# One-hots and step masks of a graph sort built eight at a time by packed instructions

**Profile.** One profiled execution on the slowest core, in us unless ns is written; L12 is line 12 of the kernel. 1 busy time (PEld: TensorE's weight loads), 2 busy tenths in 40 slices (PEclk: granted clock), 3 DMA queues, 4 the chain that ended last, 5 costly groups with the idle time before them and its releaser, 6 DMA issues.

```text
span 1291.1 us, 30685 instructions
## 1 busy us (share of the span) xinstructions
PE 961.7 (74%) x8166; PEld 679.6 (53%) x8167; DVE 876.8 (68%) x2733; ACT 660.2 (51%) x2024; POOL 634.8 (49%) x652
## 2 busy tenths in 40 slices
PE   2256767786757876667678696862899999999996
PEld 1134555245533554234456455762677777777774
DVE  6888899789987998666555546668455555555553
ACT  0557788367964997344333243432544444444442
POOL 2680776654777577753666110123344444444442
PEclk9998788578986899675555577875899999999998
DMA  4122333352333233433444012231022222222221
GB/s 120 42 91 75 95 99 87 99 112 62 99 104 107 83 105 106 139 119 115 151 151 139 1 60 74 94 116 47 22 42 41 41 41 42 44 45 41 41 41 22
DMA packets 60042, 101.78 MB, mean 79 GB/s; under 512 B 10829, under 2 KB 43579, under 8 KB 59934
## 3 DMA queue, kind: packets, MB, share of 16 engines
q0 software_dynamic: 29520, 65.96, 20.9%
q1 hardware_dynamic: 30414, 34.53, 8.2%
HBM read 83.24 MB, written 17.22 MB: 78 GB/s over the span
## 4 chain that ended last, share of the span: by engine, by line
PE 48%; DVE 23%; ACT 9%; issue 9%; DVEq 5%; DMA 3%; POOL 2%; POOLq 0%; ACTq 0%; SPq 0%
PE bank L936 8%; PE bank L923 5%; ACT Wall L994 5%; PE bank L779 4%; PE bank L925 4%; DVEq L1429 4%; PE bank L924 4%; PE bank L792 4%; DVE RA L1436 4%; PE bank L938 3%; DVE RB L1424 3%; PE bank L781 3%; ACT RB L1000 3%; PE bank L780 3%; DVE Wall L1372 2%
## 5 line engine op out<-in xcount | busy, mean ns | idle before, releaser
L620 POOL DMA_INDIRECT Wall<-xl_d,gbuf x391 | 377.2, 965 | 237.8 <-PE bank L781 122.8
L1000 ACT ACTIVATE RB<-RB,gbuf 128x128 f16<-128x128 f16 x488 | 192.5, 396 | 219.6 <-DVE RB L1424 219.1
L779 PE MATMUL bank<-Wall,RB 128*128 x488 | 165.9, 340 | 150.9 <-ACT RB L1000 74.5
L994 ACT ACTIVATE Wall<-Wall 128x128 f32<-128x128 f16 x782 | 252.7, 391 | 44.1 <-DVE Wall L1372 42.7
L1436 DVE TENSOR_TENSOR RA<-RA,bank 128x256 f32 x488 | 201.2, 412 | 66.5 <-PE bank L781 64.1
L1424 DVE TENSOR_SCALAR RB<-RB,gbuf 128x128 f16<-128x128 f16 x488 | 168.9, 347 | 58.4 <-issue 37.2
L779 PEld LDWEIGHTS bank<-Wall,RB 128*128 128x128 f16 x488 | 54.0, 111 | 264.1 <-issue 259.5
L667 POOL DMA_INDIRECT out_dram<-RA,slot_tok x56 | 88.8, 1586 | 199.8 <-DVE RA L1683 192.3
L745 PE MATMUL bank<-Wall 128*128 128x128 f16 (+1 forms) x1564 | 150.1, 238 | 38.8 <-DVE Wall L1373 32.4
L1111 ACT ACTIVATE RA<-bank,b1T 128x128 f32<-128x128 f32 x448 | 127.7, 368 | 87.7 <-PE bank L925 86.1
L780 PE MATMUL bank<-Wall,RB 128*128 x488 | 169.5, 347 | 0.0
(11 more groups left out here) (302 smaller groups left out, 1559.7 us busy)
## 6 DMA issues: line engine op xcount, KB each, us to landing
stage<-in_L_ffn_W SPq DMA_DIRECT2D x11, 1024.0 KB, 5.2
Wall<-xl_d,gbuf POOLq DMA_INDIRECT x391
Wall<-in_L_ffn_W SPq DMA_DIRECT2D x5, 1024.0 KB, 5.2
Wall<-in_x SPq DMA_DIRECT2D x4, 640.0 KB, 6.9
xl_d<-Wall SPq DMA_DIRECT2D x4, 640.0 KB
out_dram<-RB SPq DMA_DIRECT2D x4, 640.0 KB
xn_d<-RA SPq DMA_DIRECT2D x4, 640.0 KB
RB<-in_x SPq DMA_DIRECT2D x1, 2304.0 KB, 12.5
```

The source lines that it names most:

```text
L620: pool.indirect_dma_start(out=ring[:, t % RING * 2 * D:(t % RING + 1) * 2 * D], out_offset=None, in_=xl_d, in_offset=bass.IndirectOffsetOn ...
L779: mm(o, Sw[:, n % SWR, 0, :], ring[:, bass.ds(at, D)], start=True, stop=False)
L994: last = act.activation(lo_word[:, s, k, :], lo_hot[:, s, :], ACT.Copy, scale=epay[:, n, 2 + k:3 + k])
L1000: act.activation(Sw[:, n % SWR, 1, :], Sw[:, n % SWR, 0, :], ACT.Copy, scale=rec_r[:, n:n + 1]).then_inc(sw_built, 1)
```

**Old kernel.**

| | us |
|---|---|
| median of 3 | 1290.64 (1289.95 to 1291.2) |
| profiled execution, its time | 1292.84 |
| profiled execution, its span | 1291.1 |
| PE busy | 961.7 (74%) |
| DVE busy | 876.8 (68%) |
| ACT busy | 660.2 (51%) |
| POOL busy | 634.8 (49%) |
| mean granted TensorE clock | 0.829 |

**Computes.**

```python
def gnn(feat, row, col, val, W1, b1, W2, b2, eps, offset, scale):
    aggr = segment_sum(val[:, None] * feat[col], row, 3125) + (1 + eps) * feat
    h = relu(relu(aggr @ W1 + b1) @ W2 + b2)
    return (h - mean(h)) * scale * rsqrt(var(h) + 1e-10) + offset
x = x + gnn(layernorm(x), src, dst, edge_weight, ...)
x = x + ffn(layernorm(x))     # 8 experts, top 2, 256 -> 1024 -> 256
```

**Change tried.** One-hots of the sort are built for eight columns by one `tensor_tensor`, with the eight columns (or steps) innermost, so that both inputs and the output are packed 16-bit rows of eight; the table `rep` repeats each number eight times. The mask of the steps is built for eight steps by a comparison and a multiplication, 16 steps ahead in place of 6; keys and weights of the records are kept as f16. The one-hots and spreads of the ranks get blocks outermost and, after the first chunk, a replicated operand. In the first chunk VectorE makes the second payload word, ScalarE the first only. The loads of table words into registers no longer carry a runtime bounds check. The first chunk has 80 columns.

```diff
-    CH = (79, 104, 104, EC - 287)
+    CH = (80, 104, 104, EC - 288)
+    HB = 8
-    LEAD = 6
-    SWR = 8
+    LEAD = 2 * HB
+    SWB = 3
-    SR = 8
+    SR = 2 * HB
...
+            link(pool.iota(iota_i[:, 0:HB * P], [[1, P], [0, HB]], base=P, channel_multiplier=0))
+            link(pool.tensor_copy(rep, iota_i[:, 0:HB * P].rearrange("p (n c) -> p n c", c=HB)))
+            link(pool.tensor_copy(own_rep, own_h.rearrange("p (b a) -> p b a", a=1).to_broadcast([N2, NB, RG])))
+            link(pool.tensor_copy(blk_rep, iota_h[:, 0:NB].rearrange("p (b a) -> p b a", a=1).to_broadcast([P, NB, RG])))
...
-                pe.wait_ge(sort_built, n + 1)
                 pe.wait_ge(words_built, n + 1)
+                if n % HB == 0:
+                    pe.wait_ge(sort_built, n // HB + 1)
...
-                    m = mm(bank[0][:, j * P:j * P + SN[c]], half, hi16[:, s, 0:SN[c]],
+                    m = mm(bank[0][:, j * P:j * P + SN[c]], half, hi_hot[:, n // HB % 2, 0:SN[c], n % HB],
...
-                    words[h] = pe.value_load(slot_tab[0:1, h:h + 1], min_val=0, max_val=RING ** PACK - 1)
+                    words[h] = nc.s_assert_within(pe.value_load(slot_tab[0:1, h:h + 1]), min_val=0, max_val=RING ** PACK - 1,
+                                                  skip_runtime_bounds_check_because="a word holds PACK slots of the ring")
...
-                mm(o, Sw[:, n % SWR, 0, :], ring[:, bass.ds(at, D)], start=True, stop=False)
-                mm(o, Sw[:, n % SWR, 1, :], ring[:, bass.ds(at, D)], start=False, stop=False)
-                mm(o, Sw[:, n % SWR, 0, :], ring[:, bass.ds(at + D, D)], start=False, stop=True).then_inc(agg_mm, 1)
+                high, low = (Sw[:, n // HB % SWB, k, :, n % HB] for k in range(2))
+                mm(o, high, ring[:, bass.ds(at, D)], start=True, stop=False)
+                mm(o, low, ring[:, bass.ds(at, D)], start=False, stop=False)
+                mm(o, high, ring[:, bass.ds(at + D, D)], start=False, stop=True).then_inc(agg_mm, 1)
...
-                act.wait_ge(hot_built, n + 1)
-                for k in range(2):
-                    last = act.activation(lo_word[:, s, k, :], lo_hot[:, s, :], ACT.Copy, scale=epay[:, n, 2 + k:3 + k])
+                act.wait_ge(hot_built, n // HB + 1)
+                for k in range(1 if n < CH[0] else 2):
+                    last = act.activation(lo_word[:, n % SR, k, :], lo_hot[:, n // HB % 2, :, n % HB], ACT.Copy, scale=pay[k][:, n:n + 1])
...
-                act.wait_ge(sw_hi, n + 1)
-                act.activation(Sw[:, n % SWR, 1, :], Sw[:, n % SWR, 0, :], ACT.Copy, scale=rec_r[:, n:n + 1]).then_inc(sw_built, 1)
+                act.wait_ge(sw_hi, n // HB + 1)
+                act.activation(Sw[:, n // HB % SWB, 1, :, n % HB], Sw[:, n // HB % SWB, 0, :, n % HB], ACT.Copy,
+                               scale=rec_r[:, n:n + 1]).then_inc(sw_built, 1)
...
-            def sort_build(n):
-                s, c = n % SR, max(k for k in range(NCH) if T0[k] <= n)
-                if n >= SR:
-                    dve.wait_ge(sort_mm, n - SR + 1)
-                dve.tensor_scalar(lo_hot[:, s, :], iota_h[:, 0:P], epay[:, n, 0:1], None, ALU.is_equal).then_inc(hot_built, 1)
-                dve.tensor_scalar(hi16[:, s, 0:SN[c]], iota_h[:, 0:SN[c]], epay[:, n, 1:2], None, ALU.is_equal).then_inc(sort_built, 1)
+            def sort_batch(j, w):
+                n, s = j * HB, j % 2
+                c = max(k for k in range(NCH) if T0[k] <= n)
+                along = lambda a, rows: a[:, n:n + w].rearrange("p (a c) -> p a c", a=1).to_broadcast([P, rows, w])
+                if j >= 2:
+                    dve.wait_ge(sort_mm, n - HB)
+                dve.tensor_tensor(lo_hot[:, s, :, 0:w], rep[:, :, 0:w], along(lane_h, P), ALU.is_equal).then_inc(hot_built, 1)
+                if c == 0:
+                    dve.wait_ge(hot_built, j + 1)
+                    dve.tensor_tensor(lo_word[:, n % SR:n % SR + w, 1, :].rearrange("p c n -> p n c"), lo_hot[:, s, :, 0:w],
+                                      along(pay[1], P), ALU.mult)
+                dve.tensor_tensor(hi_hot[:, s, 0:SN[c], 0:w], rep[:, 0:SN[c], 0:w], along(step_h, SN[c]), ALU.is_equal
+                                  ).then_inc(sort_built, 1)
...
-            def sw_high(n):
-                if n >= SWR:
-                    dve.wait_ge(agg_mm, n - SWR + 1)
-                dve.tensor_scalar(Sw[:, n % SWR, 0, :], iota_k[:, :], rec_key[:, n:n + 1], rec_w[:, n:n + 1],
-                                  ALU.is_equal, ALU.mult).then_inc(sw_hi, 1)
+            def sw_batch(j):
+                n, s = j * HB, j % SWB
+                along = lambda a: a[:, n:n + HB].rearrange("p (a c) -> p a c", a=1).to_broadcast([P, P, HB])
+                if j >= SWB:
+                    dve.wait_ge(agg_mm, (j - SWB + 1) * HB)
+                link(dve.tensor_tensor(Sw[:, s, 0, :, :], rep, along(rec_key), ALU.is_equal))
+                dve.tensor_tensor(Sw[:, s, 0, :, :], Sw[:, s, 0, :, :], along(rec_w), ALU.mult).then_inc(sw_hi, 1)
...
-                return dve.value_load(blk_tab[0:1, n:n + 1], min_val=0, max_val=NB * D)
+                return nc.s_assert_within(dve.value_load(blk_tab[0:1, n:n + 1]), min_val=0, max_val=NB * D,
+                                          skip_runtime_bounds_check_because="a step's block is one of NB or the one after them")
...
-                        while k < CH[c + 1] and sort_tick(c, k) <= i:
-                            sort_build(T0[c + 1] + k)
-                            k += 1
+                        while k < CH[c + 1] and sort_tick(c, k) - 1 <= i:
+                            sort_batch((T0[c + 1] + k) // HB, min(HB, CH[c + 1] - k))
+                            k += HB
...
-                    if SB[c] + i + LEAD < STEPS:
-                        sw_high(SB[c] + i + LEAD)
+                    if (SB[c] + i) % HB == 0 and SB[c] + i + LEAD < STEPS:
+                        sw_batch((SB[c] + i + LEAD) // HB)
```

More of the change, by code:

```diff
@@ L35, in moe_gnn_program @@
     EREST = E - EFULL * P
-    CH = (79, 104, 104, EC - 287)
+    CH = (80, 104, 104, EC - 288)
     NCH = len(CH)
+    HB = 8
     T0 = [sum(CH[:c]) for c in range(NCH)]
-    SN = [-(-(C + NB - 1) // 4) * 4 for C in CH]
+    SN = [-(-(C + NB - 1) // HB) * HB for C in CH]
     SB = [sum(SN[:c]) for c in range(NCH)]
@@ L42, in moe_gnn_program @@
     CMAX = max(CH) + max(CH) % 2
-    assert max(SN) <= P
+    assert max(SN) <= P and all(t % HB == 0 for t in T0)
     RG = 20
     RING = 32
-    LEAD = 6
-    SWR = 8
+    LEAD = 2 * HB
+    SWB = 3
     LAG = 5
-    SR = 8
+    SR = 2 * HB
     PACK = 4
@@ L119, in moe_gnn_program @@
         for k in range(2):
-            e_oh.append(f32view(Wall, at, CMAX * NB // 2).bitcast(F16).rearrange("p (t b) -> p t b", b=NB))
+            e_oh.append(f32view(Wall, at, CMAX * NB // 2).bitcast(F16).rearrange("p (b t) -> p b t", b=NB))
             at += CMAX * NB // 2
@@ L124, in moe_gnn_program @@
         for k in range(3):
-            spread_d.append(f32view(Wall, at, RG * NB // 2).bitcast(F16)[0:N2, :].rearrange("p (t b) -> p t b", b=NB))
+            spread_d.append(f32view(Wall, at, RG * NB // 2).bitcast(F16)[0:N2, :].rearrange("p (b t) -> p b t", b=NB))
             at += RG * NB // 2
+        blk_rep = f32view(Wall, at, RG * NB // 2).bitcast(F16).rearrange("p (b t) -> p b t", b=NB)
+        own_rep = f32view(Wall, at + RG * NB // 2, RG * NB // 2).bitcast(F16)[0:N2, :].rearrange("p (b t) -> p b t", b=NB)
+        at += RG * NB
         incl, base = (f32view(Wall, at + k * P, P)[0:NB, :] for k in range(2))
@@ L136, in moe_gnn_program @@
         PAY = 4
[L137 to L141, removed]
+        at += at % 2
+        pay = [f32view(Wall, at + k * (EC + 1), EC) for k in range(2)]
+        pay_h = [w.bitcast(F16).rearrange("p (c two) -> p c two", two=2) for w in pay]
+        at += 2 * (EC + 1)
+        lane_h, step_h = (f32view(Wall, at + k * (EC + 1) // 2, (EC + 1) // 2).bitcast(F16) for k in range(2))
+        at += EC + 1
+        lo_hot, hi_hot = (f32view(Wall, at + k * SR * P // 2, SR * P // 2).bitcast(F16)
+                          .rearrange("p (s n c) -> p s n c", s=2, c=HB) for k in range(2))
+        at += SR * P
         lo_word = f32view(Wall, at, SR * 2 * P).rearrange("p (s k n) -> p s k n", s=SR, k=2)
         at += SR * 2 * P
-        hi16 = f32view(Wall, at, SR * P // 2).bitcast(F16).rearrange("p (s n) -> p s n", s=SR)
-        at += SR * P // 2
         pos_f, step_f = (f32view(Wall, at + k * P, P) for k in range(2))
@@ L182, in moe_gnn_program @@
         rec_i = rec_all[:, 0:EC].bitcast(I32)
-        rec_key, rec_w, rec_r = (rec_all[:, EC + k * STEPS:EC + (k + 1) * STEPS] for k in range(3))
-        at = EC + 3 * STEPS
-        at += at % 2
+        at = EC + 1
+        rec_key, rec_w = (rec_all[:, at + k * STEPS // 2:at + (k + 1) * STEPS // 2].bitcast(F16) for k in range(2))
+        rec_r = rec_all[:, at + STEPS:at + 2 * STEPS]
+        at += 2 * STEPS
```

(79 more changed lines are left out.)

4 lines of the change are left out of this document (1 added, 3 removed).

**Effect.** New time over old: 1.114, so slower.

The kernel after takes 1439.9 us (median of 8, 1431.5 to 1441.4) against 1291.8 (1290.0 to 1293.3): the ratio is 1.114, 95% interval 1.111 to 1.116, so it is slower by 148 us. The profiled execution has a span of 1438.5 us.

What follows compares the result with a forecast made beforehand. The prediction took VectorE as the limit to be removed, with ScalarE's scalings and 1.23 us per gather bounding what remains; gains of 6, 25 and 19 us, together 50, gave 1241 us, range 1205 to 1270.

Steps and rivals of the forecast that it cites:

- the sum itself: Over the sorting and adding: 6 us in the first sort, 25 beside the sorts, 19 in the last chunk, together 50 us.
- ScalarE keeps its three scalings: After the first chunk: ScalarE still does three scalings per column and step, so most of VectorE's saving falls off the path.
- its way to end slower: Eight-wide interleaving slows ScalarE's scalings or TensorE's reads: 0.1 us on about 1190 scalings, 119 us, about 1310 us; chance 0.08.
- VectorE's durations: One-hot and mask instructions: 0.6 to 0.75 us for 1024 packed elements, about 150 us in all; VectorE stops being the limit.
- three gains: 6 us in the first sort, 25 us from gathers from 128 to 352 us, 19 us in the last chunk.
- The 25 us: From 128 to 352 us: 33 missing gathers are 40 us, of which 25 are taken, since ScalarE becomes the next limit.
- The 19 us: Last chunk, steps without a weight conversion: 0.15 us less on 128 steps, 19 us.
- The third gain: First sort: it loses one of ScalarE's two scalings per column, put at 6 us.

**Why the prediction was wrong.**

The prediction was 1241 us, with a range of 1205 to 1270, and faster with a chance of 0.88; the kernel took 1439.9 us, 148 us more than before.

**The main cause** is the stride at which the second one-hot is read. To make eight columns one packed instruction, the change puts the eight innermost, so that the elements of TensorE's moving operand in each sort product lie 16 bytes apart. A product of 128 columns then follows the one before after 0.23 us, where rows took 0.057 us at the fast and 0.108 at the slow pace of TensorE, and there are 4 x 391 of them. TensorE became the limit of the loops that sort and add. Laying out this one tile in rows again gave back 103 of 148 us (1336.5 us); giving only this stride to the old kernel cost it 160 us (1452.8 us).

**Part of it came by TensorE's pace.** In the three chunks that are added beside a sort, the products of a step were 0.21 us apart (the level of 1.2 GHz) in 287 of 360 steps, before in 137; in the others they were 0.11 us apart (2.4 GHz). This is counted from the starts of the last two of a step's three products, the few in between going to the nearer side. At 0.1 us for each of three products, 150 more such steps are an estimated 45 us of TensorE's time, out of the 158 us that these chunks lost. With this tile alone in rows again it was 119 of 360, and with this stride given to the old kernel 240, so the slow pace came and went with the stride; by what means is open. The stride costs without it too: in the old kernel with the strided tile, a chunk mostly at the fast pace took 31 us more than before, one mostly at the slow pace 55 us more.

**The second cause** came into sight only when the first was taken away: ScalarE's scalings of the interleaved tiles took 0.96 and 0.52 us in place of 0.40 and 0.39. With the masks alone in rows nothing was gained (1437.0 us at best). With all three tiles in rows the kernel took 1320.9 us, 16 us below the 1336.5 with the second one-hot alone in rows, though VectorE's instructions had by then become slow (1.22 us for eight columns). What ScalarE costs by itself was not isolated; with the second one-hot alone in rows the three chunks beside a sort still took 68 us more than before (491.3 in place of 423.7), and ScalarE was busy 444 us of them.

**The step that failed** is the sum itself: it took the work of TensorE and ScalarE as unchanged, since no instruction was added to them ("ScalarE keeps its three scalings"). It priced a changed layout only on the engine that writes it. The prediction named the right danger as its way to end slower, slow scalings or slow reads, but put it at 0.08 and priced it by ScalarE alone, at 0.1 us a scaling. Measured were 0.56 and 0.13 us on the scalings and 0.16 us on each of 1564 sort products (mean 400 ns in place of 238), which it did not price: 1564 x 0.16 = 250 us more, part of which fell into idle time of TensorE. Its figure for that case does not add up either: 119 us on top of a forecast of 1241 is 1360, not 1310.

**VectorE's durations were right.** 1024 packed elements took 0.69 us (0.6 to 0.75 estimated), and VectorE's busy time from 160 to 224 us fell from 62.02 to 24.13 us.

**What they were worth was not.** The prediction had three gains. Four columns innermost in place of eight keep the instruction packed (0.42 us for 512 elements) and halve the readers' stride, and this kernel took 1257.1 us, 34 us below before. Its loops of additions took 43 us less, and the prediction had 25 + 19 = 44, but that the sums agree is luck. The 25 us were to come from gathers that start earlier beside the sorts: there were 149 from 128 to 352 us, as before, and the three chunks with a sort, that is 360 of the 488 steps, became 5.5 us shorter, with VectorE relieved of 66 us of work. The strided read held some of this back: a stride of 8 bytes alone, given to the old kernel, made the same three chunks 13 us longer. The 19 us were to come from the last chunk: it became 38 us shorter, and it did so in the kernel with all the slow reads as well (159.1 us in place of 197.2), since nothing is sorted there. Of these 38 us, 28 lie in the 21 longest gaps between additions (over 2.2 us, with a conversion of expert weights or a wait for TensorE in them), which the prediction did not price, and 10 in the rest, which it put at 19. The third gain, 6 us in the first sort, was wrong in sign: the first addition came at 140.9 us in place of 135.1. And behind the loops every version with the larger mask buffer took 6 to 8 us longer, where the old kernel with only a strided tile did not (535.0 and 533.9 us, 535.1 before). The late load of `x1`, 2048 KB in place of 768, and the wait of 11 us for expert weights behind it stand there; the prediction left this out.

The Trainium skill has the rule that bears on this: "SBUF — State Buffer", in the section "Door 1: The DMA port swizzle", notes on cachelines that SBUF has lines of 16 bytes, that at least two hits to a line are needed for full bandwidth and that an access to a new line pays a penalty. The runs agree on the cliff at one element a line (0.23 us a product), and differ on the second half: with two elements a line the product still took 0.12 us where rows took 0.057, and the measurement decides.

What stays open: what the kernel with all tiles in rows loses at the start (9 us) and beside the sorts (43 us), which of the edits shortened the last chunk (the removal of the bounds checks was not tried alone, nor the masks made 16 steps ahead), and why TensorE's slow pace comes with the stride.

**What to carry to other kernels.**

When a layout is changed to make the writer fast, price every reader by its new stride before counting the writer's gain: here one writer's instruction for eight columns is read back by dozens of instructions, each column by column. An interleave can have a width that serves both better: four 16-bit columns kept the writer packed and cost the sort product 0.12 us, where eight cost 0.23 and rows 0.057. Slack on an engine is no protection: TensorE was idle 29% of the time from 160 to 224 us before the change, and 2% after it. And a total that comes out as forecast proves no term: split it by stage, as the 43 us above, before the terms are believed.

**What the runs showed of the hardware.**

- A product with 128 moving columns of 16-bit elements followed the one before after 0.057 us in rows at 2.4 GHz, 0.108 in rows at 1.2 GHz, 0.12 at a stride of 8 bytes and 0.23 at 16 bytes. At 8 bytes it was 0.119 us where the 256-column products next to it went at 0.21 us, and (1.11 - 0.30) / 7 = 0.116 us where they went at 0.11 us; at 16 bytes it was 0.22 to 0.23 us beside either. The strided reads did not follow TensorE's clock. Both strides come to some 1.8 ns for each new 16 bytes that are touched.
- ScalarE, 128 elements: 0.39 us in rows, 0.40 reading at 8 bytes, 0.52 reading at 16, 0.57 reading and writing at 8, 0.96 reading and writing at 16.
- VectorE's one-hot of one column took 0.52 us written at 16 bytes, 0.28 in rows.
- The granted clock of the records was 1.00 from 160 to 224 us in the kernel after, and yet its products of 256 columns were 0.21 us apart, as they were at 0.50 later. Timeline of TensorE there:

```profile
213.84 0.42 PE L799 MATMUL bank<-Wall,RB 128*128 x1
214.05 0.42 PE L800 MATMUL bank<-Wall,RB 128*128 x1
```

So hold a clock that the profile gives against the distance between two starts before anything is built on it.
